# Channel mix's receptance as seven half-size block products, with layer norm and squares moved between engines

**Profile.** The page is one execution under the profiler, slowest core; times in us unless marked ns, Lnnn a source line. Parts: engine busy times, 40 slices in busy tenths (PEclk is TensorE's granted clock), DMA queues, the critical chain, the costliest instruction groups (busy, mean ns, idle before and its releaser), DMA issues. The chain is left out here.

```text
span 3601.0 us, 84335 instructions
## 1 busy us (share of the span) xinstructions
PE 3476.2 (97%) x27796; PEld 2878.3 (80%) x27796; DVE 2640.7 (73%) x5834; ACT 2385.3 (66%) x4170; POOL 2061.1 (57%) x1830
## 2 busy tenths in 40 slices
PE   5999999999999999999999999978999999999999
PEld 4788888888888888888888888857777777777777
DVE  6787878787877777787878787757666666666664
ACT  3778788777787877778778777764444444444443
POOL 3676777777676767677777767662333333333333
PEclk9999999999999999999999999988999999999999
DMA  4544353444444444435354444331111111111111
GB/s 131 134 120 143 112 146 117 142 120 137 124 136 122 133 130 126 137 117 146 112 144 119 141 118 139 108 108 49 57 60 57 61 56 62 55 63 53 64 52 47
DMA packets 412454, 377.84 MB, mean 105 GB/s; under 512 B 31857, under 2 KB 326897, under 8 KB 412402
## 3 DMA queue, kind: packets, MB, share of 16 engines
q1 hardware_dynamic: 412402, 377.16, 35.0%
HBM read 242.30 MB, written 134.22 MB: 105 GB/s over the span
## 5 line engine op out<-in xcount | busy, mean ns | idle before, releaser
L398 POOL TENSOR_TENSOR probs_lo<-probs,probs_hi 128x512 f16<-128x512 f32 x1024 | 1182.5, 1163 | 587.7 <-ACT probs L457 587.5
L450 ACT ACTIVATE probs_hi<-bank,exp_scale 128x512 f16<-128x512 f32 x1024 | 702.8, 686 | 242.3 <-PE bank L863 229.2
L457 ACT ACTIVATE probs<-bank,exp_scale 128x512 f32<-128x512 f32 x1024 | 705.3, 689 | 85.7 <-POOL probs_lo L398 85.7
L763 DVE TENSOR_REDUCE row_max<-bank 128x2 f32<-128x512 f32 x1024 | 665.5, 682 | 9.0 <-PE bank L904 8.7
L1226 POOL TENSOR_TENSOR tanh_r<-tanh_r,y_sb 128x512 f32<-128x512 f32 x128 | 201.8, 1585 | 598.3 <-DVE tanh_r L1345 594.0
L904 PE MATMUL bank<-k_stack,q_stack 96*128 96x256 f16 x2048 | 397.6, 276 | 8.4 <-DVE row_max L763 6.0
L863 PE MATMUL bank<-q_stack,k_stack 97*128 97x256 f16 x2048 | 394.2, 273 | 2.4 <-DMA q_stack<-max_row 1.5
L885 PE MATMUL bank<-v_sb,probs_hi 128*128 128x65 f16 x2048 | 319.8, 196 | 44.8 <-POOL probs_lo L398 36.7
L1237 ACT ACTIVATE kact<-bank 128x512 f32<-128x512 f32 x128 | 76.6, 598 | 415.6 <-PE bank L1395 415.6
L885 PEld LDWEIGHTS bank<-v_sb,probs_hi 128*128 128x128 f16 x2048 | 196.9, 96 | 179.3 <-issue 77.4
L934 PE MATMUL bank<-ctx_hi,wk_hi 128*128 128x256 f32 x1024 | 311.6, 304 | 10.9 <-POOL ctx_lo L407 10.9
(11 more groups left out here) (166 smaller groups left out, 10711.9 us busy)
## 6 DMA issues: line engine op xcount, KB each, us to landing
k_stack<-parts_dram SPq DMA_DIRECT2D x384, 128.0 KB, 2.8
q_stack<-parts_dram SPq DMA_DIRECT2D x384, 128.0 KB, 2.8
ctx_raw<-in_ctx_t SPq DMA_DIRECT2D x64, 512.0 KB, 4.2
x_sb<-in_x SPq DMA_DIRECT2D x128, 256.0 KB, 3.1
parts_dram<-parts_k SPq DMA_DIRECT2D x128, 256.0 KB, 2.9
parts_dram<-parts_q SPq DMA_DIRECT2D x128, 256.0 KB, 2.5
res<-in_x SPq DMA_DIRECT2D x128, 256.0 KB, 2.8
x_dram<-res SPq DMA_DIRECT2D x128, 256.0 KB, 2.8
```

Source lines behind the costliest of these rows:

```text
L398: nc.gpsimd.tensor_tensor(probs_lo[u % HALVES][:, :, :], probs[u % 2][:, :, :], probs_hi[u % HALVES][:, :, :], ALU.subtract).then_inc(prob ...
L450: nc.scalar.activation(probs_hi[u % HALVES][:, :, :].rearrange("p a t -> p (a t)"), st_bank[u % 2][:, :], ACT.Exp, scale=exp_scale[:, n % ...
L457: nc.scalar.activation(probs[u % 2][:, :, :].rearrange("p a t -> p (a t)"), st_bank[u % 2][:, :], ACT.Exp, scale=exp_scale[:, n % 2:n % 2 ...
L763: nc.vector.tensor_reduce(row_max[:, u, :], s_bank[u % 2][:, :].rearrange("p (j t) -> p j t", j=T), AX.X, ALU.max).then_inc(max_ready, 1)
```

**Starting point.**

| | us |
|---|---|
| median of three runs (3604.58 to 3606.52) | 3606.27 |
| profiled execution | 3602.97 |
| its span | 3601.0 |
| TensorE matmul busy | 3476.2 (97%) |
| VectorE busy | 2640.7 (73%) |
| ScalarE busy | 2385.3 (66%) |
| GpSimd busy | 2061.1 (57%) |

**Computes.**

```python
x = x + tanh(g_xattn) * attention(layernorm(x), ctx, ctx)     # 16 heads of 32
h = layernorm(x)
prev = concatenate([zeros, h[:, :-1, :]], axis=1)
xr = mu_r * h + (1 - mu_r) * prev
xk = mu_k * h + (1 - mu_k) * prev
r = sigmoid(xr @ W_r.T)                                       # the receptance
k = square(relu(xk @ W_k.T))
x = x + tanh(g_ffn) * (r * (k @ W_v.T))
```

**Patch.** The receptance, with tokens and features halved into blocks, is computed as seven block products instead of eight, by Strassen's scheme. VectorE forms three sums of left blocks in tiles of their own and one in place; GpSimd forms the sums of the weights once, at the end of the attention pass. Each product is 12 matmuls of 256 columns; the results collect in three PSUM banks, and VectorE joins them over five operations. ScalarE copies the first product out. The normalisation, the squares and the high part of `mixed_k` move to ScalarE, and the copy of the transposes into `xt` goes: VectorE mixes straight out of PSUM. Three input buffers in place of two let the load of a step's input go out ahead of the stores. The split weights of the channel mix have tiles of their own at the start of the memory, over those of the attention that are done earlier, and `W_k` and `W_r` are loaded at another place. Cut to its core:

```diff
+        def receptance_parts(to):
+            raw = mix_raw["mix_r"][:, :, :]
+            return ((to[:, 0:2, :, :].rearrange("p i a d -> p (i a) d"), raw[:, :, 0:D // 2]),
+                    (to[:, 2, :, :], mix_quarters("r")(1, 1)), (to[:, 3:7, :, :], mix_sums))
...
-        r_bank = psum[4:6]
+        r_bank = psum[4], psum[5], psum[3]
...
+        def quarter(features, half):
+            return mixed["r"][:, 2 * features:2 * features + 2, tokens(half)]
+        LEFT = ((1, quarter(0, 0)), (2, quarter(1, 0)), (4, quarter(1, 1)), (7, r_sums[:, 0, :, :]),
+                (5, quarter(0, 1)), (6, r_sums[:, 1, :, :]), (3, r_sums[:, 2, :, :]))
+        PRODUCTS = (1, 6, 2, 7, 5, 4, 3)
+        RIGHT = range(7)
...
+            def step(s, n, q):
+                if has(n + 2):
+                    for j in range(T):
+                        sp.dma_start(x_sb[(n + 2) % 3][j][:, :], rows(x1, s + 2, j)).then_inc(x_in[(n + 2) % 3][j], DMA_INC)
+                if has(n):
+                    for j in range(T):
                         sp.wait_ge(out_ready, T * s + j + 1)
                         sp.dma_start(rows(out, s, j), tanh_r[:, j, :]).then_inc(out_sent[j], DMA_INC)
...
+            def deviation(s):
+                pool.wait_ge(ln_step, 9 * (s + 1))
+                nc.gpsimd.tensor_tensor(rstd[:, :], var_eps[:, :], minus_half[:, 0:T], ALU.pow).then_inc(rstd_ready, 1)
...
+            def normalise(s, n, j):
+                if j == 0:
+                    act.wait_ge(centre_ready, s + 1)
+                    if n > 0:
+                        act.wait_ge(xt_psum, C * s)
+                nc.scalar.activation(xn[:, j, :], x_sb[n % 3][j][:, :], ACT.Identity, bias=centre[:, j:j + 1],
+                                     scale=rstd[:, j:j + 1]).then_inc(xn_ready, 1)
+            def copy_first(s):
+                act.wait_ge(r_psum, 7 * s + after(1))
+                nc.scalar.activation(r_first[:, :, :], r_psum_bank(0), ACT.Copy).then_inc(r_copied, 1)
...
+            def left_hi(s, n, i):
+                product, left = LEFT[i]
+                if i == 0:
+                    act.wait_ge(r_mixed, C * (s + 1))
+                    if n > 0:
+                        act.wait_ge(r_psum, 7 * s)
+                if i >= 3:
+                    act.wait_ge(r_summed, 4 * s + i - 2)
+                nc.scalar.activation(m_hi["r"][:, product - 1, :, :], left, ACT.Copy).then_inc(r_hi, 1)
+            def step(s, n, q):
+                if has(n):
+                    relu(s, n, 0)
+                    square(s, n, 0)
+                    left_hi(s, n, 3)
+                    square_hi(s, n, 0)
                 if has(n + 1):
-                    for c in range(C):
-                        mixed_hi(s + 1, n + 1, c)
+                    normalise(s + 1, n + 1, 0)
+                    normalise(s + 1, n + 1, 1)
+                if has(n):
+                    relu(s, n, 1)
+                    square(s, n, 1)
+                if has(n + 1):
+                    normalise(s + 1, n + 1, 2)
+                    normalise(s + 1, n + 1, 3)
+                if has(n):
+                    left_hi(s, n, 4)
+                    square_hi(s, n, 1)
+                    relu(s, n, 2)
+                    square(s, n, 2)
+                    left_hi(s, n, 5)
+                    left_hi(s, n, 6)
+                    square_hi(s, n, 2)
+                    relu(s, n, 3)
+                    square(s, n, 3)
+                    copy_first(s)
+                if has(n + 1):
+                    transposed(s + 1, n + 1, 0)
+                if has(n):
+                    square_hi(s, n, 3)
+                    tanh_first(s, n)
+                if has(n + 1):
+                    mixed_hi(s + 1, n + 1, 0)
+                    transposed(s + 1, n + 1, 1)
+                    mixed_hi(s + 1, n + 1, 1)
+                if has(n):
+                    tanh(s, 1, 1, R22_DONE)
+                if has(n + 1):
+                    transposed(s + 1, n + 1, 2)
+                    mixed_hi(s + 1, n + 1, 2)
+                if has(n):
+                    tanh(s, 1, 0, R21_DONE)
+                if has(n + 1):
+                    transposed(s + 1, n + 1, 3)
+                if has(n):
+                    tanh(s, 0, 1, R12_DONE)
+                if has(n + 1):
+                    mixed_hi(s + 1, n + 1, 3)
+                    for i in range(3):
+                        left_hi(s + 1, n + 1, i)
...
+            def join(out, part, bank):
+                nc.vector.tensor_tensor(out, part, r_psum_bank(bank), ALU.add).then_inc(r_joined, 1)
+            def r12_first(s, n):
+                dve.wait_ge(r_copied, s + 1)
+                dve.wait_ge(r_psum, 7 * s + after(6))
+                if n > 0:
+                    for j in range(2):
+                        dve.wait_ge(out_sent[j], DMA_INC * s)
+                join(result(0, 1), r_first[:, :, :], 1)
...
+            def r22(s):
+                dve.wait_ge(r_psum, 7 * s + after(5))
+                dve.wait_ge(r_joined, 5 * s + R22_FIRST)
+                join(result(1, 1), result(1, 1), 2)
...
+            def step(s, n, q):
                 if has(n + 1):
-                    statistics(s + 1, n + 1)
+                    statistics(s + 1, n + 1, q + ((n + 1) // 3 - n // 3))
                     dve.wait_ge(ln_step, 9 * (s + 1) + T)
                     if n >= 0:
                         dve.wait_ge(xn_ready, T * (s + 1))
                 if has(n):
-                    square_lo(s, 0)
+                    left_lo(s, 2)
                 if has(n + 1):
                     variance(s + 1)
                 if has(n):
-                    square_lo(s, 1)
+                    left_lo(s, 3)
                 if has(n + 1):
-                    normalise(s + 1, n + 1)
-                if has(n):
-                    for c in range(2, C):
+                    centred(s + 1)
+                if has(n):
+                    for i in range(4, 7):
+                        left_lo(s, i)
+                    for c in range(C - 1):
                         square_lo(s, c)
+                    r12_first(s, n)
                 if has(n + 1):
-                    for c in range(C):
-                        mix_k(s + 1, n + 1, c)
-                        if n >= 0:
-                            mix_r(s + 1, c)
-                    if n < 0:
-                        for c in range(C):
-                            mix_r(s + 1, c)
-                for c in range(C):
-                    if has(n + 1):
-                        mix_r_lo(s + 1, n + 1, c)
+                    mix_both(s + 1, 0)
+                if has(n):
+                    square_lo(s, C - 1)
+                if has(n + 1):
+                    mixed_lo(s + 1, 0)
+                if has(n):
+                    r22_first(s, n)
+                if has(n + 1):
+                    mix_both(s + 1, 1)
+                if has(n):
+                    r22(s)
+                if has(n + 1):
+                    mixed_lo(s + 1, 1)
+                if has(n):
+                    r21(s)
+                if has(n + 1):
+                    mix_both(s + 1, 2)
+                if has(n):
+                    r12(s)
+                if has(n + 1):
+                    mixed_lo(s + 1, 2)
+                    mix_both(s + 1, 3)
+                    mixed_lo(s + 1, 3)
+                    for i in range(4):
+                        r_sum(s + 1, i)
+                for j in range(T):
+                    if has(n + 1) and j < 2:
+                        left_lo(s + 1, j)
                     if has(n):
-                        product(s, c)
+                        product(s, j)
...
-            def receptance(s, n, j):
-                if j == 0:
-                    pe.wait_ge(r_lo, C * (s + 1))
-                if n > 0 or j >= 2:
-                    pe.wait_ge(tanh_ready, T * s + j - 1)
-                token_product("r", m_hi["r"], m_lo["r"], r_bank[j % 2], j).then_inc(r_psum, 1)
+            def receptance(s, n, product):
+                index = [p for p, _ in LEFT].index(product) + 1
+                pe.wait_ge(r_lo, 7 * s + index)
+                if product == 1 and n > 0:
+                    pe.wait_ge(tanh_ready, T * s)
+                if product == 2:
+                    pe.wait_ge(r_copied, s + 1)
+                if product == 7:
+                    pe.wait_ge(r_joined, 5 * s + R12_FIRST)
+                if product == 5:
+                    pe.wait_ge(relu_ready, C * (s + 1))
+                if product == 4:
+                    pe.wait_ge(r_joined, 5 * s + R22_FIRST)
+                if product == 3:
+                    pe.wait_ge(r_joined, 5 * s + R22_DONE)
+                bank = r_psum_bank({1: 0, 2: 0, 6: 1, 7: 1, 4: 1, 5: 2, 3: 2}[product])
+                fresh = product in (1, 6, 5)
+                i = product - 1
+                for j in range(2):
+                    at = slice(j * P, (j + 1) * P)
+                    for f in range(2):
```

(133 more changed lines are left out.)

145 lines of the change are left out of this document (82 added, 63 removed).

**After the run.** The edit hardly moved the run time (-0.34%).

The changed kernel takes 3593.78 us (median of 8 runs, 3589.75 to 3596.28) against 3605.44 us before (8 runs): a ratio of 0.9966, with a 95% interval of 0.9956 to 0.9976. The profiled execution is the longest of the eight, 3596.28 us.

The account below looks back on a forecast made before the run. TensorE was taken to bound the channel mix; 55 us saved over 32 steps, partly returned by new waits, made steps of 35.1 to 36.1 us (-27 to +5 us in all), start perhaps 1 or 2 more: 3592 us, range 3562 to 3622.

Parts of the forecast that it names:

- the 55 us: Channel mix, 32 steps: fewer matmul time on TensorE and the end of the wait for the normalised tile, taken together.
- The saving on TensorE: Receptance: 48 matmuls of 512 columns become 84 of 256, removing 1.36 us of TensorE a step.
- The old wait: Channel mix: TensorE's wait for the normalised tile, 9.5 us over 26 steps, should go, saving 0.37 us a step.
- The new wait: Product 2 waits for ScalarE's copy of product 1, ending at 15.1 to 15.8 us, wanted near 14: 1.1 to 1.9 us.
- the 0.3 us that product 3 was to wait perhaps: Channel mix step: product 3 perhaps waits 0.3 us more for VectorE's join.
- The start: Start of the channel-mix pass: stays bound by the reload of x1; the larger weight split may add 1 or 2 us.

**Why the time was forecast well, and which steps of the forecast missed.**

**The main cause.** The kernel became faster by 11.7 us because TensorE no longer waits, once a step, for the normalised tile that its first transposes read, and taking the squares off GpSimd is enough to end that wait. With the four squares of a step moved to ScalarE, and their high parts put directly behind them, the kernel before went from 3603.56 to 3584.94 us. That part of a step in which TensorE does the receptance and the transposes fell from 13.43 to 12.85 us; 32 times 0.58 is 18.6 us, as much as was measured. Three input buffers alone gave 3602.30 us, within the spread of the kernel before.

By which way the squares made the tile late is not parted. With them moved, VectorE's four normalisations start 2.3 us earlier in the step (9.5 us after the first key matmul, before 11.8), and take 1.92 us in place of 2.63, with no square running on GpSimd beside them. Either is more than the 0.54 us that TensorE waited, and no run has one without the other, nor the moved high parts without the squares.

**The seven products gave back all that they saved.** They need 11.63 us for that part of the step when nothing waits (measured as 13.05 us with an eighth product in the waits, less its 1.42 us), 1.22 less than the 12.85. But TensorE then waits 1.21 us a step for ScalarE and VectorE, so the changed kernel takes 12.84 us (1.27 and 12.90 in the mean of the steps). Its steps are as long as with the squares alone moved, 35.35 and 35.37 us; what it lacks of the 18.6 us lies outside them, mostly in the start and the first two steps. Filling the waits with twelve useless matmuls a step cost 5.9 us, not the 45 us (32 times 1.42) that they take by themselves. With three buffers, layer norm and squares moved, but the receptance as it was, the kernel took 3577.31 us, 16.5 us less than the changed one. Even with the late operations moved forward in the lists of ScalarE and VectorE, which ended much of the waiting, the kernel with seven products took 3579.57 us, no less than that.

**The time: 3592 us was forecast, with a range of 3562 to 3622; 3593.78 us was measured.** The direction was right, and so was the reason given for why most of the 55 us that fewer matmuls and the end of the old wait were worth would not be seen: a new wait of TensorE for ScalarE's copy of product 1. The sum was added up loosely. Its terms give 35.3 to 36.4 us a step (35.95 less 1.36 and 0.37, plus 1.1 to 2.2), where 35.1 to 36.1 was written, and a copy that ends at 15.8 us where 14 is wanted costs 1.8 us and not 1.9; 35.35 was measured. That the time came so near is in part luck: the errors of the two savings nearly cancel (1.73 us a step forecast together, 1.80 measured), and the steps came out at the quick end of what was written while the start was 3 to 4 us slower than was thought.

**The saving on TensorE, forecast as 1.36 us a step: 1.22 measured.** 48 matmuls of 512 columns at 0.233 us less 84 of 256 at 0.117 counts steady distances only, and takes the second from the attention pass. In the step the 48 take 11.44 us (0.26 above that count, read with the squares moved alone) and the 84 take 10.22 (0.39 above it, read with the eighth product). The restart behind a group of transposes is no dearer in the short form: the second matmul comes 0.32 us after the first in place of 0.23, or 0.20 in place of 0.12, three times a step in either. The remaining 0.13 us is the steady distance: here twelve matmuls of 256 columns take 1.42 us, 0.118 to 0.119 each.

**The old wait, forecast as worth 0.37 us a step: 0.58 measured.** This term of the sum was mis-sized. The forecast took it from the list of waits, 9.5 us in 26. That is idle time counted from the modelled end of the last matmul, which lies 0.16 us past the 0.23 us after which the next one usually starts. The Trainium skill says of TensorE's entries in a trace that their end is estimated and not observed ("Perfetto Trace Analysis", section "Tensor Engine Instruction (MATMUL, LD_WEIGHTS)"). The trace before agrees: 0.37 us listed, 0.54 us between the starts (0.77 us where 0.23 is usual). The new waits show it too: 0.41 and 0.35 us are listed in the mean, where the starts of one step are 0.61 and 0.49 us further apart than usual.

**The new wait, forecast as 1.1 to 1.9 us a step for product 2 behind the copy of product 1: 1.21 measured, but in two places.** The copy was forecast to end 15.1 to 15.8 us into the step, and it ended at 15.2 (3007.56 us, counted from the start of VectorE's last multiplication of the step before, at 2992.39). The larger part, though, comes before it: 0.61 us at product 6, whose left operand stands in the same list, then 0.49 at product 2, and 0.1 in slower restarts. The forecast named that operand only as work ahead of the copy. As the copy stands where it does in ScalarE's list in any case, it alone would have held product 2 about as long as the two waits together; no run moves only one of the two operations. With both operations moved forward in ScalarE's list the kernel took 3582.96 us, 10.8 less. Of the 0.3 us that product 3 was to wait perhaps, nothing is listed.

**The start, forecast as 1 or 2 us more: about 5 us.** From the attention's last power to the first transposes it took 123.6 us before and 127.5 us after, and the first two steps took 1.4 us more. This is more than the spread: in the four traces with the larger weight split this stretch takes 127.5 to 129.0 us, in the four others 122.6 to 125.4. GpSimd forms the weight sums in the list ahead of the attention's last biases. The timeline of GpSimd in the changed kernel:

```profile
2413.31 2.50 POOL L487 TENSOR_TENSOR mix_sums_raw<-mix_r_raw 128x512 f32<-128x512 f32 x2
2415.76 3.52 POOL L487 TENSOR_TENSOR mix_sums_raw<-mix_r_raw,mix_sums_raw 128x512 f32<-128x512 f32 x2
2419.24 4.57 POOL L451 TENSOR_TENSOR res<-res,out_bias 128x512 f32<-128x512 f32 x2
```

Read from the trace, the two sums of sums end at 2419.28 us, ScalarE's high parts of the receptance's weights start at 2419.31, VectorE's low parts follow until 2427.7, and the first of the last two residual sums, which before started at 2420.32 us, starts behind them at 2427.63: 2.6 us more than the 4.7 by which this trace was behind already. No run took this chain alone out of the changed kernel, so that it costs the start its time is not shown.

**What stays open.** The 16.5 us between the changed kernel and the one of 3577.31 us, with the receptance as it was, are more than the products explain. About 10 are in the steps (32 times the difference of 35.35 and 35.03 us). In a step read from each trace, keys and values, the same matmuls in both, take 22.44 us with the seven products and 22.29 without; and the receptance and transposes of the faster kernel take 12.74 us where the same matmuls take 12.85 with the squares alone moved. So its matmuls follow each other more closely, and why was not found. About 4 more are in the first two steps, which took 56.4 us from the first transposes to the third power with the products, and 52.3 without.

**What to carry to other kernels.**

An algorithm with fewer matmuls pays only if its operands and its hand-overs come in time: before building it, follow the list of each engine that feeds TensorE up to the operation that is waited for. Where TensorE is almost always busy, look at what its one short wait hangs on, the list ahead of it and the work that runs beside it; moving four small operations off GpSimd was worth 18.6 us here, and an eighth of the products nothing. Size a wait of TensorE by the distance between starts, not by the idle time listed.

**What the runs showed that was not expected.**

The same matmuls run in two rhythms. The 48 value matmuls of a step take 11.28 us before (from 3047.42 to the first key matmul at 3058.70 us), with the squares moved and with three buffers, and 11.09 us with squares and normalisation on ScalarE, three buffers and the receptance as it was (3035.75 to 3046.84 us), at a granted clock of 1.00 in all of them. That is 1.7%, and it recurs, smaller, in the receptance with the transposes (12.74 against 12.85 us). Two of the three parts, the squares and the buffers, were tried alone and neither brings it; the normalisation on ScalarE was not tried by itself, and the cause stays open.
